# Moving the row transfers and late stores of a selective scan from the sync queue to ScalarE's queue

**Profiler page.** How to read it: one execution, slowest core, us unless ns; L and a number is a source line. 1 busy time by engine, 2 the same in 40 slices (tenths; PEclk the granted TensorE clock), 3 DMA queues, 4 the chain that set the end, 5 groups by cost and what they waited for, 6 DMA issues and landing times. The chain is left out here.

```text
span 784.0 us, 12980 instructions
## 1 busy us (share of the span) xinstructions
PE 613.3 (78%) x5075; PEld 426.7 (54%) x5075; DVE 485.0 (62%) x622; ACT 352.0 (45%) x554; POOL 410.0 (52%) x310
## 2 busy tenths in 40 slices
PE   2859535776688987788765799999998888669997
PEld 1536301222233332233445699999995676369996
DVE  6243987988799889999537745444212362466532
ACT  1325763554445585555254404444411354464440
POOL 1030077878799989999454515445533111055451
PEclk9969855555557575566756859999996798769998
DMA  7040579999999999999062004221000000212200
GB/s 155 1 97 4 104 149 222 196 189 202 188 223 226 201 221 204 221 224 213 2 181 71 1 0 143 71 72 30 0 2 0 1 3 4 71 57 71 86 1 23
DMA packets 61817, 80.95 MB, mean 103 GB/s; under 512 B 35576, under 2 KB 51044, under 8 KB 61764
## 3 DMA queue, kind: packets, MB, share of 16 engines
q1 hardware_dynamic: 60688, 79.54, 44.7%
q10 hardware_dynamic: 1076, 0.68, 0.4%
HBM read 77.47 MB, written 2.73 MB: 102 GB/s over the span
## 5 line engine op out<-in xcount | busy, mean ns | idle before, releaser
L899 POOL TENSOR_TENSOR xs<-xs,bb 128x888 f32<-128x888 f32 x128 | 242.6, 1924 | 80.6 <-ACT bb L789 47.0
L999 DVE TENSOR_TENSOR_SCAN hs<-PS,xs 128x888 f32<-128x888 f32 x128 | 247.7, 1989 | 32.5 <-POOL xs L899 21.4
L1476 POOL TENSOR_TENSOR moe_hid_lo<-moe_hid,moe_hid_hi 128x592 fp32r<-128x592 f32 x72 | 109.2, 1541 | 121.3 <-ACT moe_hid_hi L1648 120.8
L844 ACT ACTIVATE PS<-PS,a_neg 128x864 f32<-128x864 f32 x128 | 121.7, 959 | 75.8 <-PE PS L644 74.7
L644 PE MATMUL PS<-rows_bc,sel 12*128 12x444 bf16 x256 | 63.2, 497 | 82.7 <-DVE hs L999 68.9
L667 PE MATMUL PS<-hs,c_diag 128*32 128x192 f32 x1184 | 109.0, 503 | 0.0
L1654 ACT ACTIVATE moe_hid<-PS,VB 128x592 f32<-128x592 f32 x72 | 54.3, 756 | 116.7 <-PE PS L1521 108.0
L1521 PE MATMUL PS<-moe_x_hi,moe_w_hi 128*128 128x296 f32 x288 | 89.0, 319 | 19.0 <-issue 16.5
L1538 PE MATMUL PS<-moe_w_hi,moe_hid_hi 128*128 128x192 f32 (+1 forms) x360 | 100.8, 280 | 0.9 <-DVE moe_gT L1763 0.9
L1538 PE MATMUL PS<-moe_w_lo,moe_hid_hi 128*128 128x192 f32 (+1 forms) x360 | 100.6, 280 | 0.0
L1538 PE MATMUL PS<-moe_w_hi,moe_hid_lo 128*128 128x192 f32 (+1 forms) x360 | 100.3, 279 | 0.0
(11 more groups left out here) (251 smaller groups left out, 828.9 us busy)
## 6 DMA issues: line engine op xcount, KB each, us to landing
xs<-x_rows SPq DMA_DIRECT2D x96, 444.0 KB, 8.5
xs<-x_rows SPq DMA_DIRECT2D x32, 333.0 KB, 7.6
moe_w<-in_L_ffn_w SPq DMA_DIRECT2D x8, 576.0 KB, 5.1
moe_w<-in_L_ffn_w SPq DMA_DIRECT2D x8, 384.0 KB, 3.1
moe_w<-in_L_ffn_w SPq DMA_DIRECT2D x16, 192.0 KB, 3.8
moe_w<-in_L_ffn_W SPq DMA_DIRECT2D x8, 288.0 KB, 3.0
img<-in_x SPq DMA_DIRECT2D x3, 576.0 KB, 7.5
moe_w<-in_L_ffn_W SPq DMA_DIRECT2D x8, 192.0 KB, 2.3
```

Source lines behind the costliest of these rows:

```text
L844: act.activation(d, d, ACT.Exp, scale=a_neg[:, 0:1]).then_inc(s_da, 1)
L899: pool.tensor_tensor(x, x, bb[:, b % 2, :].unsqueeze(1).to_broadcast([128, GRP, T]), ALU.mult).then_inc(s_u, 1)
L999: dve.tensor_tensor_scan(hs[:, b % 2, :, :, c].rearrange("p f t -> p (f t)"), decay_ps(n), xs[:, c, :], 0.0, ALU.mult, ALU.add).then_inc(s ...
L1476: pool.tensor_tensor(hid_p[s][1][:, m, :], hid[(s * MC + m) % 3][:, :], hid_p[s][0][:, m, :].bitcast(F32), ALU.subtract).then_inc(s_hlo, 1)
```

**Timings so far.**

| what | value |
|---|---|
| time, median of 3 runs | 789.14 us (783.0 to 792.5) |
| the profiled execution's own time | 786.05 us |
| its span | 784.0 us |
| granted TensorE clock, mean | 0.761 |
| first and last start of a scan (L999) | 100.9 and 380.6 us |
| one scan (L999), 128 in all | 1.982 us, the median |
| VectorE busy in 160 to 180 us | 15.79 us of 20 |
| VectorE busy in 320 to 340 us | 19.05 us of 20 |
| DMA in 117 to 140, 160 to 180, 320 to 340 us | 225, 190, 219 GB/s |

**Reference program.**

```python
def step(h, inp):
    x_t, dt_t, B_t, C_t = inp
    dA = jnp.exp(dt_t[..., None] * A)
    h = dA * h + (dt_t * x_t)[..., None] * B_t[:, None, :]
    y_t = jnp.einsum('bdn,bn->bd', h, C_t)
    return (h, y_t)
...
dt = jax.nn.softplus(xp @ W_dt + b_dt)
y = _selective_scan(xp, dt, A, Bm, Cm) + xp * D
```

**Modification.** Three helpers take the issuing engine as an argument. In the scan loop ScalarE issues the stores of rows for two images ahead (after step 1), the loads of rows and x_short for the next image (after step 6; after step 1 in image 0), and the second half's stores of dt*x (after step 7 of images 1 to 4). The first half's stores of dt*x, and the stores of rows for images 0 and 1 and loads for image 0, stay on the sync queue, and the store for image 1 now comes ahead of the first load of x.

```diff
+        def store_x(eng, p, i):
...
+        def store_rows(eng, b):
...
+        def load_rows(eng, b):
...
                 for i in range(KI):
-                    store_x(0, i)
-                store_rows(0)
+                    store_x(sp, 0, i)
+                store_rows(sp, 0)
+                store_rows(sp, 1)
                 load_x(0, 0)
-                load_rows(0)
+                load_rows(sp, 0)
                 for j in range(1, STEPS // 2):
                     load_x(0, j)
-                store_rows(1)
                 for b in range(1, B):
-                    load_rows(b)
-                    if b + 1 < B:
-                        store_rows(b + 1)
                     for j in range(STEPS // 2):
                         sp.wait_ge(s_sc, STEPS * (b - 1) + 2 * j + 2)
                         load_x(b, j)
-                    if 2 <= b < 2 + KI:
-                        store_x(1, b - 2)
...
                     if c == 3:
                         copy_short(b)
+                    if c == 1 and b + 2 < B:
+                        store_rows(act, b + 2)
+                    if c == (6 if b else 1) and b + 1 < B:
+                        load_rows(act, b + 1)
+                    if c == 7 and 1 <= b < 1 + KI:
+                        store_x(act, 1, b - 1)
```

More of the change, by code:

```diff
@@ L530, in half_bank @@
             return bank(KI * p + i)[:, 0:HT]
+        def store_x(eng, p, i):
+            m = ORDER[i]
+            eng.wait_ge(s_dtc, dt_chain(DTX, KI * p + i + 1))
+            eng.dma_start(x_d[HB * p:HB * (p + 1), m, :, :].rearrange("b p t -> p b t"),
+                         dtx[:, m, HT * p:HT * (p + 1)].rearrange("p (b t) -> p b t", t=T)).then_inc(s_xw[i // 2], 16)
+        def store_rows(eng, b):
+            eng.wait_ge(s_lo, KI * (b // HB + 1))
+            eng.dma_start(bc_d[b].rearrange("r p t -> p r t"),
+                         parts[:, :, :, b * T:(b + 1) * T].rearrange("p i k t -> p (i k) t")
+                         ).then_inc(s_wr[b % 2], 16)
+        def load_rows(eng, b):
+            eng.wait_ge(s_wr[b % 2], 16 * (b // 2 + 1))
+            from_one(eng, s_pdt, STEPS * (b - 1))
+            src = bc_d[b].rearrange("r (c g f) t -> g r c (f t)", c=C4, g=2)
+            for g in range(2):
+                eng.dma_start(rows[32 * g:32 * g + ROWS, b % 2, :, :], src[g]).then_inc(s_rd[b % 2], 16)
+            for i in range(2):
+                eng.wait_ge(s_xw[i], 32 * (b // HB + 1))
+            from_one(eng, s_px, b - 1)
+            eng.dma_start(xr[XR:XR + KI, b % 2, :],
+                         x_d[b, :, P - GRP // 2:P, :].rearrange("m p t -> m (p t)")).then_inc(s_rd[b % 2], 16)
         with nc.Block() as block:
@@ L543, in _ @@
                 sp.dma_start(w_out[:, :, :], A["L0_attn_W_out"].rearrange("(k p) d -> p k d", p=P)).then_inc(s_wout, 16)
[L545 to L567, removed]
                 def load_x(b, j):
```

**Outcome.** Slower: a run takes 3.7% more time than it did.

| what | before | after |
|---|---|---|
| time, median | 786.07 us (4 runs, 781.05 to 792.5) | 817.67 us (4 runs, 810.83 to 825.53) |
| ratio after to before | | 1.037 (95% interval 1.024 to 1.050) |
| the profiled execution's own time, and its span | 786.05, 784.0 us | 820.07, 818.0 us |
| first scan's start to last scan's end | 100.9 to 382.6: 281.7 us | 104.8 to 423.5: 318.7 us |

The kernel became 3.7% slower. The longest of the four runs after was in a slower state of the chip, and the ratio leaves it out. The span grew by 34 us; the scan stage alone grew by 37 us and began 3.9 us later, and the stages behind it took 7 us less (394.5 against 401.4 us), for which no run shows the cause. A second set of runs of the kernel before, which the experiments are compared with, had a median of 789.95 us (7 runs).

A forecast was written before the change was run, and what follows sets the result against it. The prediction took VectorE to bound the scan stage, with the DMA close behind. From 789 us it took 12 us for the stores leaving the queue of x and added 2 us at the start: 779 us, range 764 to 800 us.

The forecast's parts named there:

- What bounds the stage, and how much could come back: Scan stage: VectorE bounds, DMA close behind; scans fill 254 of 282 us, and a better order can give back only 30 us.
- The gain from taking the stores out of the queue of x: Scan stage: small-packet stores no longer delay loads of x; a third to a half of 30 us comes back, 12 us.
- The start, 2 us: Start of scan stage: the store of rows for image 1, now ahead of the first load of x, costs about 2 us.
- ScalarE's 2 us of issuing per image: Scan loop: ScalarE issues about 2 us more per image, but runs one or two steps ahead, so little shows.
- the lateness of the loads: Next image's rows, asked for after step 6: landing 6 us after issue, 15 images wait 1 to 1.5 us each; 805 us.

**Why the prediction was wrong.**

The forecast was 779 us, faster; 818 us was measured against 786 us. The main cause: ScalarE issues the loads of rows and x_short for the next image only after step 6 of the image before, and they land after TensorE needs them for the next image's first decay. That costs 44 us. TensorE waited for these loads (x_short, 6.9 KB of dt*x, is the last of them) 92 us in 14 images, and VectorE, whose scans come two engines behind, waited with it. With that one position changed to after step 1, everything else as in the change, the kernel took 767.94 us.

- **What bounds the stage, and how much could come back.** The prediction had VectorE as the bound with the DMA close behind, and 30 us of VectorE's waits to be had. This held: the best variant was 22 us below the kernel before (767.94 against 789.95), with a scan stage of 268.6 us of which the 128 scans fill 254.
- **The gain from taking the stores out of the queue of x: 12 us forecast.** With the stores alone on ScalarE's queue, and the loads of rows back on the sync queue, the kernel took 773.79 us: a gain of 16 us, where 10 us were forecast, 12 less 2 for the start. The mechanism was there, but the size is partly luck. VectorE's idle time before its scans fell by 6.1 us in image 1 (counted from 0), which has another cause (next point), and by 8.5 us in images 2 to 6, while the stores of dt*x last; there the loads of x landed in 8.5 us at the median, against 10.5 us with the stores in their queue. The Trainium skill, "DMA: Bandwidth & Descriptors", section "Issuing engines are not separate DMA queues", says that issuing from several engines saves only the sequencer's time for the issue, since all run on the same 16 DMA engines. The trace doesn't show that saving as the source: in the kernel before, the sync queue stood 135 us of 260 waiting for scans to free slots. The measured gain decides. From image 4 on the stores of rows, and all stores of dt*x in the scan stage, were issued only one to three scans earlier than in the kernel before; how much of the 8.5 us is the other queue and how much that moment, no run separated.
- **The start, 2 us.** The first scan began 3.9 us later. In the trace of a kernel whose start was left as before it began 1.9 us later all the same, so that 2 us is not refuted. What the prediction missed is what this step gains: in the kernel before, the sync queue waits from 98.3 to 109.9 us for the store of rows for image 1 to land, with the loads of x for image 1 behind that wait. With the store ahead of the first load of x, VectorE's idle time in image 1 was 0.7 to 1.5 us in four kernels, against 7.2 and 7.4 us in the two without. So this term is by estimate a gain of some 4 us, 6 less 2, rather than a cost of 2, though no run moved this store alone; the store stands on the sync queue in all of these kernels.
- **ScalarE's 2 us of issuing per image, said to show little.** This held: issuing the same amount five steps earlier gave the fastest kernel, 767.94 us. Its scan stage, 268.6 us, isn't shorter than the 266.0 us with the loads back on the sync queue; the 6 us between the two lie behind the stage (393.7 against 400.3 us in the traces), and no run shows why.
- **The step that failed: the lateness of the loads was left out of the sum.** The prediction knew it, but only as an "if": one and a half scans, 3 us, until TensorE can use the loads, and 1 to 1.5 us of waiting in each of 15 images if they land 6 us after their issue, 805 us in all. By these figures TensorE would wait 3 us, and no row stood behind taking half of that off; 15 times 1 to 1.5 us on 789 us is 804 to 812 us. It came so, and larger. From the first of the three issues to the spread it took 5.9 to 9.9 us, 7.8 us the median of 14 images, about 2 us of it issuing. The cost is 44 us, the difference to the kernel with the loads put back (1.037 against 0.981 as ratios to the kernel before, which was measured beside each), or 3.1 us in each of the 14 images whose loads were late; those of image 1 are issued after step 1 of image 0. In the traces the scan stage alone is 53 us longer (318.7 against 266.0 us), and VectorE's waits before its scans make up 52 us of that (70 against 18 us). The rows at hand said so: other transfers on the busy DMA took 6.9 and 8.5 us to land, while one and a half scans are 3 us. A time to landing that is measured under load should have been put into the sum for these loads too, not kept as an "if".
- **Not on ScalarE's queue as such.** With all transfers on the sync queue but these loads issued late, the kernel took 816.93 us, 27 us more than the kernel before. That the changed kernel loses 44 us by its late loads doesn't need the queue: it issues them about one scan later still, 2 us in each of 14 images, 28 us by estimate.

Why it wasn't absorbed: while VectorE waits, it frees no slot of x, so that no load of x is issued either. In the scan stage the DMA share fell from 0.93 to 0.84 and the rate from 198 to 175 GB/s. The sync queue waited for scans to free slots 226 us of 305, against 135 of 260 before. So VectorE's waits for GpSimd, 21.4 us before and 5.7 us after, did not come back as time; they were traded for a longer wait. The granted TensorE clock of the stage also moved, 0.59 before, 0.54 after, 0.65 with the loads put back; how much of the times it carries was not separated, but the wait that grew ends with a DMA, not with a matmul.

The sum as it came out: 790, less 16 for the stores' move (the start in it), plus 44 for the late loads: 818 us. Both terms are differences to the kernel with only the stores moved, so that the sum closes by itself; it shows the sizes and proves nothing more.

**What to carry to other kernels.**

When a transfer moves to another queue, its moment of issue moves too: note how long before its use it is issued, and set that against the landing time of transfers in the same loaded stretch, with the issues ahead of it. The Trainium skill, "DMA: Bandwidth & Descriptors", in "Rules for kernel authors", advises to issue early and wait late; here the runs agree, issuing after step 4 instead of 6 being worth 37 us, and after step 1 another 12 us. Look as well for a wait inside the queue: a load that must wait for a store to land holds up every issue behind it, here for 11.0 us, with the loads of x for image 1 behind it.

**What was not expected of the hardware.**

Small loads on a queue of their own landed hardly sooner beside a busy stream than behind it. From the end of the issue of the last of three loads, 6.9 KB, to its use it took 3.8 to 7.8 us, 5.5 us the median of 14 images, on ScalarE's queue beside the loads of x; on the sync queue behind four of them it took 4.2 to 7.7 us, 6.4 us the median. And loads of x landed sooner when stores of many small packets (17152 packets for 1.48 MB on ScalarE's queue, from 130 to 370 us) were issued from the other queue: while the stores of dt*x last, in 8.5 us at the median against 10.5 us with the stores in their queue, and afterwards in 7.9 against 8.1 us. The stores were issued one to three scans earlier, too, so that not all of this need be the queue.
